# Reordering ahead of the cross attention of a decoder layer, and products of constants in the waits of the FFN attention

**Profile.** One profiled execution on the slowest core, in us unless ns is written; L12 is line 12 of the kernel. 1 busy time (PEld: TensorE's weight loads), 2 busy tenths in 40 slices (PEclk: granted clock), 3 DMA queues, 4 the chain that ended last, 5 costly groups with the idle time before them and its releaser, 6 DMA issues.

```text
span 317.3 us, 7721 instructions
## 1 busy us (share of the span) xinstructions
PE 292.7 (92%) x3082; PEld 236.1 (74%) x3082; DVE 236.9 (75%) x445; ACT 192.9 (61%) x429; POOL 155.3 (49%) x154
## 2 busy tenths in 40 slices
PE   8999989798998999999999999989798699999992
PEld 6867756476677889988988888878666576778761
DVE  5986655778868888888848879889369726687676
ACT  1767697757567787778747878851482196245210
POOL 5501244300039999999758777998049005104200
PEclk9999999999999999999999999999999699999997
DMA  7500000000000000009200000000000000000000
GB/s 253 210 2 0 1 3 2 0 2 0 0 2 3 2 4 2 2 2 360 104 4 2 2 2 2 2 3 2 4 2 0 0 0 2 0 2 0 0 19 18
DMA packets 1923, 8.10 MB, mean 26 GB/s; under 512 B 344, under 2 KB 600, under 8 KB 1632
## 3 DMA queue, kind: packets, MB, share of 16 engines
q1 hardware_dynamic: 1600, 7.08, 5.8%
q10 hardware_dynamic: 288, 0.53, 0.6%
HBM read 7.34 MB, written 0.26 MB: 24 GB/s over the span
## 4 chain that ended last, share of the span: by engine, by line
PE 74%; DVE 12%; ACT 8%; issue 3%; POOL 1%; DVEq 0%; ACTq 0%
PE ps L1055 13%; PE ps L951 9%; PE ps L938 7%; PE ps L940 4%; PE ps L613 3%; ACT sa_pt L657 3%; DVE stats L679 3%; PE ps L727 3%; PE ps L1248 3%; PE ps L1197 2%; PE ps L1077 2%; PE ps L1200 2%; PE ps L1198 2%; PE ps L729 2%; PE ps L728 2%
## 5 line engine op out<-in xcount | busy, mean ns | idle before, releaser
L386 POOL TENSOR_TENSOR probs<-probs,rc 128x768 f32<-128x768 f32 x62 | 89.6, 1465 | 45.9 <-DVE rc L2027 45.8
L2012 DVE TENSOR_REDUCE negmax<-ps 128x1 f32<-128x768 f32 x64 | 58.9, 954 | 16.8 <-PE ps L940 16.6
L1541 ACT ACTIVATE probs<-ps,negmax 128x768 f32<-128x768 f32 x64 | 57.2, 897 | 20.3 <-DVE negmax L2012 20.2
L951 PE MATMUL ps<-ident,probs 64*128 64x64 f32 x768 | 58.7, 225 | 1.0 <-DVE probsT L2021 0.9
L951 PEld LDWEIGHTS ps<-ident,probs 64*128 64x128 f32 x768 | 53.0, 138 | 4.1 <-issue 1.2
L2021 DVE COPY probsT<-ps 128x512 f32<-128x512 f32 x56 | 36.2, 681 | 0.8 <-PE ps L951 0.8
L1055 PE MATMUL ps<-probsT,vc 128*64 128x128 f32 x512 | 35.0, 279 | 0.0
L938 PE MATMUL ps<-kc_hi,q_hi 64*128 64x512 f32 x64 | 31.2, 488 | 1.3 <-ACT probs L1541 1.3
L679 DVE TENSOR_REDUCE stats<-ps 128x4 f32<-128x1024 f32 (+1 forms) x24 | 28.1, 1218 | 4.8 <-PE ps L511 3.9
L1055 PEld LDWEIGHTS ps<-probsT,vc 128*64 128x64 f32 x512 | 27.3, 136 | 5.2 <-issue 2.2
L440 POOL TENSOR_TENSOR xm_lo<-mask_rows,h2T_lo 128x512 fp32r<-128x512 f32 x8 | 11.6, 1466 | 38.6 <-ACT mask_rows L1692 23.6
(11 more groups left out here) (271 smaller groups left out, 752.8 us busy)
## 6 DMA issues: line engine op xcount, KB each, us to landing
w_raw<-d_we SPq DMA_DIRECT2D x1, 2048.0 KB, 8.6
w_raw<-d_we SPq DMA_DIRECT2D x1, 1024.0 KB, 10.5
wA<-d_a SPq DMA_DIRECT2D x1, 768.0 KB, 4.6
wkv_raw<-d_wkv ACTq DMA_DIRECT2D x1, 512.0 KB, 7.4
ctx_tok<-d_ctx SPq DMA_DIRECT2D x1, 512.0 KB, 6.8
wkv_raw<-d_wkv SPq DMA_DIRECT2D x1, 512.0 KB, 8.0
xq_w<-d_wq SPq DMA_DIRECT2D x1, 512.0 KB, 8.6
xout_w<-d_wout SPq DMA_DIRECT2D x1, 512.0 KB, 9.3
```

Source lines behind the costliest of these rows:

```text
L386: pool.tensor_tensor(p, p, rc[:, k:k + 1].to_broadcast([P, KT * P]), ALU.mult).then_inc(s_done, 1)
L951: return pe.transpose(out, pr[rows, (slot * KT + kt) * P:(slot * KT + kt + 1) * P], ident[rows, rows])
L1541: A.activation(pr[:, slot * 768:slot * 768 + 768], ps[:, 2 * u:2 * u + 2, :].rearrange("p a b -> p (a b)")[:, 0:768], ACT.Exp, bias=negmax ...
L2012: V.tensor_reduce(negmax[:, k:k + 1], ps[:, 2 * u:2 * u + 2, :].rearrange("p a b -> p (a b)")[:, 0:768], X, ALU.max, negate=True).then_inc ...
```

**Starting point.**

| what | value |
|---|---|
| time, median of 3 runs | 318.67 us (318.66 to 319.38) |
| profiled execution, own time | 319.38 us |
| span of the profile | 317.3 us |
| PE busy | 292.7 us (92%) |
| DVE busy | 236.9 us (75%) |
| ACT busy | 192.9 us (61%) |
| POOL busy | 155.3 us (49%) |
| chain that ended last, by engine | PE 74%, DVE 12%, ACT 8% |
| mean granted TensorE clock | 0.983 of full speed |

**Reference program.**

```python
def _L0_attn_ref(x, W1, b1, Wp, bp):        # 16 heads of 8, causal
    h = x @ W1 + b1
    q, k, v = ...
    w = softmax(causal(q k^T / sqrt(d)))
    return (w v) @ Wp + bp

def _L0_xattn_ref(x, latents, ...):         # x is the context, latents the tokens; 16 heads of 64
    xn, ln = layer_norm(x, g1, b1), layer_norm(latents, g2, b2)
    q = ln @ Wq
    k, v = split(concatenate([xn, ln], axis=1) @ Wkv)
    return softmax(q k^T / sqrt(64)) v @ Wout

def _L0_ffn_ref(x, ...):                    # gated causal attention, 16 query and 4 key heads, then 8 experts
    x = x + (out * sigmoid(out @ Wg + bg)) @ Wo + bo
    h2 = rmsnorm(x, ln2_w)
    return x + (expert argmax(h2 @ Wr + br) of h2)

x = _layernorm(x + _L0_attn_ref(x, ...))
x = _layernorm(x + _L0_xattn_ref(ctx_1024, x, ...))
x = _layernorm(x + _L0_ffn_ref(x, ...))
```

**Patch.** At the start GpSimd finishes the identity before it clears the mask constants, and VectorE copies the masks to their second form later, behind the split of the heads. Statistics, norm, transposes and split of the second half of the context come earlier in the four programs, as does ScalarE's copy of the padded values; two of the products of a cleared tile move. Behind the fourth round of exponentials, the sixth round of transposed scores and its exponentials are moved ahead of other work, and the output, residual and norms of the second batch element ahead of products of the cross attention's keys and queries. In the FFN attention 17 products of constants, which nobody reads, are issued between the scores of the second element.

```diff
--- before.py
+++ after.py
@@ -296,19 +296,19 @@
                 pool.memset(a.ks[:, :].rearrange("p (n r d) -> p n r d", r=4, d=HD)[:, :, 3, :], 1.0).then_inc(s_zero, 1)
 
             pool.memset(ident[:, :], 0.0).then_inc(s_c0, 1)
+            pool.wait_ge(s_c0, 1)
+            pool.affine_select(out=ident[:, :], in_=ident[:, :], compare_op=ALU.not_equal, fill=1.0,
+                               base=0, pattern=[[-1, P]], channel_multiplier=1).then_inc(s_const, 1)
             pool.memset(cS[:, :], 0.0).then_inc(s_c0, 1)
             pool.wait_ge(s_c0, 2)
-            pool.affine_select(out=ident[:, :], in_=ident[:, :], compare_op=ALU.not_equal, fill=1.0,
-                               base=0, pattern=[[-1, P]], channel_multiplier=1).then_inc(s_const, 1)
-
             pool.affine_select(out=cS[:, 0:P], in_=cS[:, 0:P], compare_op=ALU.is_ge, fill=NEG,
                                base=0, pattern=[[-1, P]], channel_multiplier=1).then_inc(s_const, 1)
+            pool.memset(a1.vp[:, :], 0.0).then_inc(s_po, 1)
+            max_slots(a1)
+            pool.wait_ge(s_po, 1)
+            pool.memset(a1.vp[:, :].rearrange("p (n c) -> p n c", c=32)[:, :, HD:HD + 1], 1.0).then_inc(s_zero, 1)
             pool.affine_select(out=cS[:, P:2 * P], in_=cS[:, P:2 * P], compare_op=ALU.is_ge, fill=NEG,
                                base=0, pattern=[[1, P]], channel_multiplier=-1).then_inc(s_const, 1)
-            max_slots(a1)
-            pool.memset(a1.vp[:, :], 0.0).then_inc(s_po, 1)
-            pool.wait_ge(s_po, 1)
-            pool.memset(a1.vp[:, :].rearrange("p (n c) -> p n c", c=32)[:, :, HD:HD + 1], 1.0).then_inc(s_zero, 1)
 
             def kv_low(s_hi, c0, s_lo):
                 w = slice(c0, c0 + 1024)
@@ -779,13 +779,12 @@
                     pe.wait_ge(a1.s_q_ev, 2)
                     cleared_products(3, 5)
                     ctx_transposes(0)
-                if r == 1:
                     cleared_products(2, 5)
                 for k in range(m):
+                    if r == 1 and k == 2:
+                        ctx_transposes(1)
                     v_chunk(vn)
                     vn += 1
-                    if r == 2 and k == 0:
-                        ctx_transposes(1)
             pe.wait_ge(s_vev, 16)
             pe_maxrows(pe, a1, 0, 4)
             pe_maxrows(pe, a1, 1, 6)
@@ -886,40 +885,41 @@
 
 
             o_transposes(0, 4)
+            pe_scoresT(pe, a1, 5)
             o_project(0, 5)
             k_chunks(1)
-            pe_scoresT(pe, a1, 5)
             pe_values(pe, a1, 1, 0)
             k_chunks(1)
             pe.wait_ge(s_st, 1)
             pe_values(pe, a1, 1, 1)
-            ln_transposes(0, 3)
             k_chunks(1)
             pe_untranspose(pe, a1, 1)
+            k_chunks(1)
+            o_transposes(1, 0)
+            ln_transposes(0, 3)
+            o_project(1, 1)
             pe.wait_ge(s_lnTs, 1)
             pe.wait_ge(s_ldq, 16)
             lat_chunk(0)
             lat_chunk(1)
-            o_transposes(1, 0)
+            k_chunks(1)
             lat_chunk(2)
-            o_project(1, 1)
             lat_chunk(3)
+            lat_chunk(4)
             k_chunks(1)
-            lat_chunk(4)
             lat_chunk(5)
-            k_chunks(1)
             lat_chunk(6)
-            k_chunks(1)
+            lat_chunk(7)
             pe.wait_ge(s_lhi, lat_hi(5))
             pe.wait_ge(s_llo, lat_lo(5))
             ln_transposes(1, 2)
-            lat_chunk(7)
             pe.wait_ge(s_lnTs, 3)
             lat_chunk(8)
             lat_chunk(9)
             pe.wait_ge(s_lnTs, 5)
-            pe.wait_ge(s_kdn, 16)
             for n in range(10, len(LCH) - 4):
+                if n == 14:
+                    pe.wait_ge(s_kdn, 16)
                 lat_chunk(n)
             bank6_read = ()
 
@@ -1121,6 +1121,11 @@
                                      start=(i == 0), stop=True, skip_group_check=True)
                 last.then_inc(s_done, 1)
 
+            def constant_products(n):
+
+                for _ in range(n):
+                    pe.matmul(bank(7, 0, 3 * P), idR, cR[:, :], start=True, stop=True)
+
             def f_gT(b):
                 if b == 0:
                     pe.wait_ge(g["x2Tsb"], 2)
@@ -1272,9 +1277,14 @@
             pe_stacks(pe, a2, 1, 0, 2)
             pe_untranspose_gate(pe, 0)
             pe_scores_shared(pe, a2, 3)
+            pe.wait_ge(g["x2Tsb"], 2)
+            constant_products(3)
             pe_scores_shared(pe, a2, 4)
+            constant_products(3)
             pe_scores_shared(pe, a2, 5)
+            constant_products(8)
             pe_maxrows(pe, a2, 1, 4)
+            constant_products(3)
             pe_scoresT_shared(pe, a2, 3)
             f_gT(0)
             pe_scoresT_shared(pe, a2, 4)
@@ -1417,29 +1427,25 @@
 
             sa_hi(0)
             sa_hi(1)
+            sa_qst(0)
+            ctx_rstd(0)
             act.wait_ge(s_ldv, 16)
             A.activation(wkvh[:, 1024:2048], wkv[:, 1024:2048], ACT.Copy).then_inc(s_vhi, 1)
-            ctx_rstd(0)
-            sa_qst(0)
             sa_qst(1)
             ctx_ln(0)
+            act.wait_ge(s_zero, 3)
+            A.activation(a1.vp[:, :].rearrange("p (n c) -> p n c", c=32)[:, :, 0:HD], hv[:, :, 2, :],
+                         ACT.Copy).then_inc(a1.s_vp, 1)
+            ctx_rstd(1)
             ctx_hi(0)
-            ctx_rstd(1)
-            for n in range(3):
-                v_out(n)
             ctx_ln(1)
-            v_out(3)
+            v_out(0)
             ctx_hi(1)
-            for n in range(4, 8):
+            for n in range(1, 7):
                 v_out(n)
             act.wait_ge(s_ldk, 16)
             A.activation(wkvh[:, 0:1024], wkv[:, 0:1024], ACT.Copy).then_inc(s_khi, 1)
-            for n in range(8, 12):
-                v_out(n)
-            act.wait_ge(s_zero, 3)
-            A.activation(a1.vp[:, :].rearrange("p (n c) -> p n c", c=32)[:, :, 0:HD], hv[:, :, 2, :],
-                         ACT.Copy).then_inc(a1.s_vp, 1)
-            for n in range(12, 16):
+            for n in range(7, 16):
                 v_out(n)
             act_maxrows(act, a1, 0, 4)
             act_maxrows(act, a1, 1, 6)
@@ -1499,31 +1505,32 @@
 
             k_hi(1)
             o_copy(0, 4)
+            act_exp(act, a1, 5)
             k_hi(1)
             ln_rstd(0, 0, 2)
-            act_exp(act, a1, 5)
+            k_hi(2)
             ln_rstd(1, 0, 2)
             k_hi(1)
+            o_copy(1, 0)
             ln_gain(0, 3).then_inc(s_lnTs, 1)
-            k_hi(1)
             lat_read(0)
             lat_read(1)
-            o_copy(1, 0)
+            ln_rstd(2, 2, 4)
             lat_read(2)
+            act.wait_ge(s_kch, 15)
+            act.wait_ge(s_lnTs, 1)
+            A.activation(lnTh[:, 0:S], lnT[:, 0:S], ACT.Copy).then_inc(s_lnTs, 1)
             lat_read(3)
-            k_hi(1)
-            ln_rstd(2, 2, 4)
             lat_read(4)
-            lat_read(5)
-            k_hi(1)
-            lat_read(6)
             ln_rstd(3, 2, 4)
             k_hi(1)
-            act.wait_ge(s_kch, 16)
-            A.activation(lnTh[:, 0:S], lnT[:, 0:S], ACT.Copy).then_inc(s_lnTs, 1)
+            lat_read(5)
+            lat_read(6)
             link(ln_gain(1, 2))
             act.wait_ge(s_lnTs, 3)
             A.activation(lnTh[:, S:2 * S], lnT[:, S:2 * S], ACT.Copy).then_inc(s_lnTs, 1)
+            lat_read(7)
+            k_hi(1)
 
 
             def x_exp(s, heads=(0, 1)):
@@ -1705,7 +1712,7 @@
                     if e % 4 == 3:
                         last.then_inc(g["yr"], 1)
 
-            for n in range(7, len(LCH) - 3):
+            for n in range(8, len(LCH) - 3):
                 lat_read(n)
             x_exp(0, (0,))
             for n in range(len(LCH) - 3, len(LCH)):
@@ -1863,18 +1870,19 @@
                 V.tensor_tensor(ks[:, m, 2, :], hv[:, m, 1, :], ks[:, m, 0, :], ALU.subtract).then_inc(a1.s_ksplit, 1)
 
             v(V.memset(warm[:, :], 0.0))
-            dve.wait_ge(s_const, 3)
+            dve.wait_ge(s_const, 1)
             V.tensor_copy(cR[:, 0:P], ident[:, :]).then_inc(s_constR, 1)
-            V.tensor_copy(cR[:, P:3 * P], cS[:, :]).then_inc(s_constR, 1)
             dve.wait_ge(s_ldA, 16)
             sa_h(0)
             sa_h(1)
             sa_h(2)
+            sa_h(3)
             sa_low(0)
-            sa_h(3)
             dve.wait_ge(s_ldc, 32)
             ctx_stats(0)
             sa_low(1)
+            dve.wait_ge(s_const, 3)
+            V.tensor_copy(cR[:, P:3 * P], cS[:, :]).then_inc(s_constR, 1)
 
             def k_stack_ev(a, b, bk):
                 kg = a.kg
@@ -1884,14 +1892,13 @@
 
             k_stack_ev(a1, 0, 2)
             ctx_shift(0)
+            ctx_stats(1)
             k_stack_ev(a1, 1, 6)
             for r in range(6):
                 dve_max(dve, a1, r, v, need)
                 if r == 0:
-                    ctx_stats(1)
+                    ctx_shift(1)
                     ctx_low(0)
```

(34 more changed lines are left out.)

**After the run.** Change in run time: -1.5%.

The changed kernel took 314.17 us (median of 4 runs, 314.0 to 314.41), beside 318.67 us for the kernel before (4 runs, 317.3 to 319.38). The ratio is 0.9848, with a 95% interval of 0.9817 to 0.9878: 1.5% faster, well inside the forecast range. The span of the profile went from 317.3 to 312.2 us, 5.1 us less, and the mean granted clock from 0.983 to 0.995. The medians differ by only 4.5 us, because the profiled execution of the kernel before was the slowest of its four.

A forecast was written before the change was run, and what follows sets the result against it. The prediction took TensorE as the limit, its idle time and half-clock products bounding the gains. Terms of 0.5 + 2.0 + 1.5 = 4.0 us off 318.67 us gave 314.7 us, range 312.4 to 317.7 us.

The forecast's parts named there:

- The stretch from 56 to 84 us: Between self and cross attention: last exponentials up to 2.7 us earlier, within 3.65 us of TensorE idle time; counted 2.0 us.
- The clock: FFN attention: products of constants hold the granted clock, 2.5 us come back; counted 1.5 us after delayed scores and exponentials.
- The start: From 20 to 38 us: context's second half earlier wins at most 1.07 us; counted 0.5 us, given VectorE's later mask copy.
- The way to a slower kernel: FFN attention clock falls anyway, fillers delay scores some 2 us, ScalarE and VectorE wait; about 320.5 us, slower 0.06.

**Why the prediction was right, and which of its terms were off.**

The forecast was 314.7 us, from a sum of 4.0 us in three terms; measured were 314.17 us, 4.5 us less than before. The main cause is the sum of three gains on TensorE, which sets the end: waits removed between the self and the cross attention (2.1 us), a fall of its clock removed in the FFN attention (2.3 us where it fell, 2.0 us in the median), and a shorter start (1.0 us). Each was measured alone: with only the order between self and cross attention changed the lowest time fell from 317.40 to 315.19 us, with only the start changed to 316.44 us, and with only the products of constants added the median fell from 319.66 to 317.68 us. The two orders add up: with both, and no products, the lowest time was 314.34 us.

That the forecast came within 0.5 us is in part luck. Its three terms together were 1.4 us too small, but they were subtracted from a median of 318.67 us over few executions, and over 20 later ones the same kernel took 319.66 us. What the terms lacked, the low starting value in large part made up.

**The stretch from 56 to 84 us, forecast at 2.0 us, was right in size.** TensorE idled there for 3.65 of 28 us, and the forecast took the last exponentials, moved up by 2.7 us, as the lever for most of it. The size held (2.1 us from the copy of the first output to the first scores of the cross attention, 24.71 instead of 26.8 us), but the lever is only half of it. With the exponentials moved and nothing else, the kernel gained 0.9 us; with all but the exponentials moved, it lost 1.7 us of the full gain. Two waits of TensorE stood in series: 1.1 us for masked exponentials, and 1.3 us for the second element's normed tokens, which depend on VectorE's queue as well as on the exponentials. The chain of waits had shown the second one: from 67 to 74 us it ran over VectorE, in the order of its program, through low parts of queries and keys, none of which TensorE waited for there. From 24.35 busy us of 28 before, TensorE comes to 25.28 with the exponentials moved alone, to 25.56 with all but them, and to 27.07 only with both.

**The clock, forecast at 1.5 us, was under-sized by 0.8 us.** The mechanism was right. Before, TensorE waited 1.8 us for VectorE's last maxima, and the granted clock went to 0.50, the 1.2 GHz level, for the products behind. By their times and mean clocks, 29 of 36 executions of the kernel before had such a fall; none of the 30 executions with the products shows its mark, and the four profiles among them show 1.00 throughout the FFN attention. The Trainium skill, "TensorE: Matmul & The Clock Gate", section "What's actually happening", has it that activity releases the throttle and that the throttled state is the default. The runs here agree: in the 4 us ahead of the eight transposes behind the last maxima TensorE was busy for 3.43 us in the changed kernel, whose clock stayed up, and for 1.93 us in the kernel before, whose clock fell. The forecast priced the half clock at 2.5 us and then took 1.0 us off, for products that stand ahead of VectorE's scores and for exponentials that take over as the limit. Neither cost showed. The maxima's stretch took 10.17 us with the products and 10.11 us without, and the way from the last maxima to the first expert product was 17.5 us with the products, 17.52 and 17.54 us without them in two executions whose clock stayed up, and 19.8 us where it fell. So there was nothing to take off.

**The start, forecast at 0.5 us, was under-sized by half.** The forecast bounded the gain of an earlier second half of the context by the idle time from 20 to 38 us (1.07 us), and took VectorE's later copy of the masks as a cost. The lever was right. Before, TensorE waited 0.4 us there for the norm of that second half, and with the new start it does not; from the first value product to the transposes behind the scores it is 17.84 us with the new start alone, instead of 18.5, so this part gave 0.65 us. The other 0.35 us lie ahead of the first value product, and so ahead of 20 us, where the forecast did not look. Before, two products of a cleared tile, whose result nobody reads (1.06 us on the chain from 18.71 us), stood there ahead of the first product of the values, whose last operand had been ready at 19.36 us, while they ran to 19.77 us. The copy of the masks cost 0.28 us of VectorE's time at 11.42 us. How the 0.35 us divide between the moved products, the earlier identity and the rest was not tried.

**The way to a slower kernel, a clock that falls nevertheless and engines that wait for each other, did not appear.** The 30 executions of the four kernels that hold the products, each kernel by itself, lie within 0.8 us, at a mean granted clock of 0.993 or more, against spreads of 2.4 to 2.8 us without them.

**The gains held to the end.** From the first scores of the cross attention to the untransposing behind the first element of the FFN attention it took 154.3 us before and 154.4 us after. TensorE was busy for 149.5 and 149.6 us of it.

**What to carry to other kernels.**

A wait that ends last may hide another behind it: list all waits of the limiting engine in the stretch, and move up the work behind each of them, since removing one alone gave 0.9 of 2.1 us here. Where the limiting engine's clock falls after a short wait (1.8 us here), products of constants that start before the wait ends are worth a trial, and they are judged by the spread of the times as much as by the median. When you bound a gain by idle time, count filler products on the chain as idle.

**What the runs showed of the hardware.**

The same waits are followed by a fall to the 1.2 GHz level in some executions and not in others. With only the order between self and cross attention changed, and with only the start changed, TensorE waited 1.8 us and 1.0 us in the FFN attention, to the tenth as in the changed kernel without products, and the clock stayed at 1.00 where that one's fell to 0.50. Nor had TensorE been busier ahead of it. In the 4 us ahead of the eight transposes it was busy for 1.94 us in each of these two, for 1.93 us in the kernel before, whose clock fell, and for 1.92 us in the changed kernel without products, whose clock fell too. The Trainium skill, "TensorE: Matmul & The Clock Gate", section "What's actually happening", calls the point at which the clock rises at the start of a kernel run-variable, because the hardware's window of activity runs free of the kernel's start. The falls here vary from execution to execution too: one program had 7 executions of 36 at 317.4 to 317.7 us and a mean clock of 0.996 or more, and 29 at 318.4 to 320.2 us and 0.982 to 0.993. A median over few executions of such a kernel carries up to 1 us of chance: the medians of the kernel before were 318.67 us of 4 executions and 319.66 us of 20.

The conversion of the identity to its second form on VectorE took 2.73 us before, ending with GpSimd's clearing of the padded values beside it (3.17 to 4.97 us), and 0.30 us after, when it ran ahead of that clearing. No run tried the clearing alone. The conversion was off the path to the end in both, as the first weights landed later.
